# A vision tower on one core: maxima of weights, half-tile transposes, a seam between stages and a normalisation loop rearranged

## The diff under test

- The maxima of the weights over partitions are made by a transpose on TensorE, a reduction on VectorE, a diagonal, and a product with ones on TensorE; the reductions on GpSimd are gone. Those of the second group of weights are made before the first attention chunk, and the preparation steps of the token stage lie one group later from the maxima on.
- In the first stage two chunks are turned together in two halves of 64 rows, with TensorE's results written in steps of 8; ScalarE and VectorE copy straight. The turns in attention take three chunks rather than four.
- The loads of images 4 to 7 are issued ahead of most late weights.
- In the last chunk of the experts, the projections of softmax chunks 0 and 1 and the scores of chunk 0 are made; two leading steps of the softmax loop are gone, and one norm is made a step later.
- `soft_out` puts the two tile parities on the two halves of the partitions, without a wait between them; `bn_back` is two full transposes in place of eight products.
- In the last normalisation `scale_dense` comes three steps after `centre` rather than two, and bank 7 is no longer cleared ahead.

```diff
-        return [14 + t]
+        return [14, 15] if t == 0 else []
...
-    return [CHUNKS - 1 + t] if t <= 2 * CHUNKS else []
+    if t >= 2 * CHUNKS:
+        return [3 * CHUNKS - 1] if t == 2 * CHUNKS + 1 else []
+    return [CHUNKS - 1 + t]
...
+            load_late(4)
+            for g in range(GROUPS - 4):
+                sp.wait_ge(rows_done, g + 1)
+                load_images(g + 4)
+                load_late(4)
+            for g in range(GROUPS):
+                load_late(5)
+                store_tokens(g)
+                if g:
+                    load_tokens(g - 1)
...
-            def max_over_partitions(a, b):
-
-                nc.gpsimd.partition_all_reduce(wmax[:, 1, a:b], wmax[:, 0, a:b], P, bass.bass_isa.ReduceOp.max
-                                               ).then_inc(prep_pool, 1)
...
             for g in range(GROUPS):
-                if g == PREP_AT[1]:
-                    pool.wait_ge(prep_dve, PRODUCTS_MAX)
-                    max_over_partitions(0, 2)
-                if g == PREP_AT[3]:
+                norms(g - GROUPS)
+                if g == PREP_AT[4]:
                     pool.wait_ge(prep_dve, EPS_ADDED)
                     inverse_root(s12[:, :, :], s12[:, :, :]).then_inc(prep_pool, 1)
-                norms(g - GROUPS)
...
+            def x16_out_half(c, bk):
+
+                act.wait_ge(x16_turned, c + 1)
+                copy(x16all[:, c * CN:c * CN + CN], bk[:, :]).then_inc(x16_ready, 1)
...
+            def maxima(n, turned):
+
+                dve.wait_ge(max_turned, turned)
+                link(v.tensor_reduce(mcol[0:n, :], bank[6][0:n, 0:P], AX.X, ALU.max))
+                link(v.tensor_scalar(mdiag[0:n, 0:n], ident[0:n, 0:n], mcol[0:n, 0:1], None, ALU.mult))
+
+            def spread_maxima(a, b, spread):
+
+                dve.wait_ge(max_spread, spread)
+                link(v.tensor_copy(wmax[:, 1, a:b], bank[6][:, P:P + b - a]))
...
+            magnitudes(SEGS[2:])
+            maxima(len(SEGS) - 2, 2)
             att_q(Chunk(0, 0, 0, False))
+            spread_maxima(2, len(SEGS), 2)
             all_chunks(dve, attention_body)
...
             def moe_body(ck):
                 t = ck.c + CHUNKS
+                if not has(ck, 1):
+                    soft_v(Chunk(0, 0, 0, False))
                 weigh(ck, 0)
...
+                if not has(ck, 1):
+                    soft_shift(Chunk(0, 0, 0, False))
+                    soft_v(Chunk(1, 1, 1, False))
                 weigh(ck, 2)
...
-            for i in range(CHUNKS + 2):
-                if i >= 2:
-                    scale_dense(i - 2)
+            for i in range(CHUNKS + 3):
+                if i >= 3:
+                    scale_dense(i - 3)
...
+            def turn32_half(n, half, bk):
+
+                pe.wait_ge(n_scaled, n + 2)
+                wait_if(pe, x32_ready, n + half)
+                rows_ = slice(64 * half, 64 * half + 64)
+                d = bk[:, :].rearrange("p (n j) -> p j n", j=8)
+                for j in range(8):
+                    last = nc.tensor.transpose(d[:, j, :], xn[rows_, j % CT, (n + j // CT) % 4, :, :].rearrange("p c d -> p (c d)"),
+                                               ident[rows_, rows_])
                 last.then_inc(x32_turned, 1)
...
                         for e in range(4):
                             moe_up(nx, 4 * half + e)
+                    else:
+                        if half:
+                            soft_scores(c0)
+                        soft_proj((c0, c1)[half])
...
-                for t2 in (0, 1):
-                    if t2 == 1:
-                        wait_apart(pe, out_even, ck.c + 1)
-                    half = slice(64 * t2, 64 * t2 + 64)
-                    for th in (0, 1):
-                        for b in (0, 1):
-                            at = 128 * th + 64 * b
-                            t = 2 * th + t2
-                            last = fmm(bk[64 * b:64 * b + 64, 64 * t:64 * t + 64], vv[half, ck.c % 3, at:at + 64],
-                                       pT[half, at:at + 64])
-                    last.then_inc(out_even if t2 == 0 else ring_full, 1)
-
-            def clear_bank7():
-
-                mm(bank[7][:, :], ones[0:1, :], zero[:, :], start=True, stop=False, skip_group_check=True)
-
-            for i in range(-2, CHUNKS + 1):
-                if 0 <= i < CHUNKS:
+                for at in range(0, 256, 64):
+                    for t2 in (0, 1):
+                        half = slice(64 * t2, 64 * t2 + 64)
+                        last = fmm(bk[half, at:at + 64], vv[half, ck.c % 3, at:at + 64], pT[half, at:at + 64])
+                last.then_inc(ring_full, 1)
+
+            for i in range(CHUNKS + 1):
+                if i < CHUNKS:
...
-                for t in range(CT):
-                    for e2 in (0, 1):
-                        half = slice(64 * e2, 64 * e2 + 64)
-                        last = fmm(bank_of(ck, "back", "y")[half, D * t:D * t + D], yT[half, c % 2, S * t:S * t + S],
-                                   ident[half, half])
+                for th in (0, 1):
+                    last = nc.tensor.transpose(bank_of(ck, "back", "y")[:, P * th:P * th + P], yT[:, c % 2, P * th:P * th + P],
+                                               ident)
                 last.then_inc(ring_full, 1)
```

More of the change, by code:

```diff
@@ L15 @@
+import itertools
 from contextlib import ExitStack
@@ L65 @@
 PRODUCTS_MAX = 16
[L66 to L71, removed]
+MAXIMA_READY = 18
+REST_MAXIMA = 59
+REST_SPREAD = 60
+PRODUCTS_SPLIT = 27
+EPS_ADDED = 35
+FACTORS_READY = 45
+WMAX_READY = 57
+SPLIT_READY = 75
+PREP_AT = (1, 2, 3, 4, 5, 6, 7)
 LN_STEPS = (4, 9, 2, 2)
@@ L245, in plan_ring @@
                 ring.plan("up", c + 1, [(f"e{4 * half + e}", "A") for e in range(4)])
+            else:
+                if half:
+                    ring.plan("soft", 0, [("s", "V")])
+                ring.plan("soft", half, [("q", "A"), ("k", "A"), ("v", "V")])
             ring.plan("down", c, [(f"k{2 * half + k}", "V") for k in (0, 1)])
-    for i in range(-2, CHUNKS + 1):
+    for i in range(CHUNKS + 1):
         if 0 <= i + 1 < CHUNKS:
@@ L298, in vit_tower @@
         wmax = sb("wmax", [P, 2, len(SEGS)])
+        mcol = sb("mcol", [len(SEGS), 1])
+        mdiag = sb("mdiag", [len(SEGS), len(SEGS)])
         def seg(t, name):
@@ L427, in vit_tower @@
         prep_pe, prep_dve, prep_pool = sem("prep_pe"), sem("prep_dve"), sem("prep_pool")
+        max_turned, max_spread = sem("maxima_turned"), sem("maxima_spread")
         rows_copied, rows_turned = sem("rows_copied_out"), sem("rows_turned")
@@ L450, in vit_tower @@
         sm_max, sm_exp, sm_sum = sem("score_max"), sem("score_exp"), sem("score_sum")
-        sm_inv, out_even = sem("score_inverse"), sem("even_tiles_done")
+        sm_inv = sem("score_inverse")
         sm_norm = sem("score_normalised")
@@ L573, in _, with load_late @@
             load_images(3)
[L574 to L582, removed]
-                    sp.dma_start(dst, src).then_inc(s_wf, 16)
[L584 to L587, removed]
+            late_loads = iter(LATE_LOADS)
+            def load_late(n):
+                for dst, src in itertools.islice(late_loads, n):
+                    sp.dma_start(dst, src).then_inc(s_wf, 16)
+            load_late(4)
[8 more added lines that the diff above has]
+                    load_tokens(g - 1)
+            load_tokens(GROUPS - 1)
             def store_weights(b):
@@ L821, in scale @@
                     act.wait_ge(n_split, n - 3)
-                    act.wait_ge(x32_ready, min(n - 3, CHUNKS))
+                    act.wait_ge(x32_ready, min(2 * (n // 2) - 2, CHUNKS))
                 for t in range(CT):
@@ L842, in x16_out @@
                 act.wait_ge(x16_turned, n + 1)
[L843 to L847, removed]
+                copy(x16all[:, c * CN:c * CN + CN], bk[:, :].bitcast(F16)[:, 0:CN]).then_inc(x16_ready, 1)
+            def x16_out_half(c, bk):
+                act.wait_ge(x16_turned, c + 1)
+                copy(x16all[:, c * CN:c * CN + CN], bk[:, :]).then_inc(x16_ready, 1)
             copy_rows(0)
@@ L859, in _ @@
                 for n in turns_at(g - GROUPS):
-                    x16_out(n, bank[4])
+                    x16_out_half(n, bank[4])
                 norms(scales_at(g - GROUPS))
@@ L882, in attention_body @@
                         att_empty(ck, name, vbuf[:, t, :])
-                if len(turns) == 2:
-                    x16_out(turns[0], bank[6])
+                first_turns = turns and turns[0] < CHUNKS
+                if first_turns:
+                    x16_out_half(turns[0], bank[6])
                 for t in range(CT):
@@ L888, in attention_body @@
                     att_q(later(ck, 1))
-                x16_out(turns[-1], bank[6])
+                if first_turns:
+                    x16_out_half(turns[1], bank[6])
+                elif turns:
+                    x16_out(turns[0], bank[6])
```

(133 more changed lines are left out.)

8 lines of the change are left out of this document (1 added, 7 removed).

## The computation

```python
# token stage: two Haar levels give 7 maps, each resized to 8x8; 7 values per token
h = feat @ W + b                                       # [128, 64, 64]
# sigmoid attention, 8 "heads" that share one token axis
h = h + relu(sigmoid((x @ Wq)(x @ Wk)^T * 8) @ (x @ Wv) @ Wo)      # x = layernorm(h)
# mixture of experts: 8 experts, top 2, 64 -> 128 -> 64, gelu
h = h + sum_e w_e * (gelu(xn @ W1[e] + b1[e]) @ W2[e] + b2[e])     # xn = layernorm(layernorm(h))
# softmax attention of 64 by 64 tokens, one head, a linear layer,
# batch norm over all images and tokens, relu, residual inside the block
y = relu(bn(softmax(q k^T / 64) @ v @ Wl + bl)); h = h + (y + x)   # x = layernorm(h)
# dense experts: softmax gate per token from the mean over the images,
# 8 experts of three layers 64 -> 64 -> 64 -> 64
h = h + sum_e w[f, e] * (relu(relu(x @ W1 + ..) @ W2 + ..) @ Wo + ..)
```

## Where the time went without the edit

| what | value |
|---|---|
| median of 3 runs | 678.37 us (677.95 to 684.18) |
| the profiled execution's own time | 678.05 us |
| its span | 676.3 us |
| granted TensorE clock, mean | 0.854 of full |
| TensorE busy | 550.6 us (81%) |
| VectorE busy | 391.4 us (58%) |
| ScalarE busy | 398.5 us (59%) |
| GpSimd busy | 289.3 us (43%) |

### Its profile

The page is one execution under the profiler, slowest core; times in us unless marked ns, Lnnn a source line. Parts: engine busy times, 40 slices in busy tenths (PEclk is TensorE's granted clock), DMA queues, the critical chain, the costliest instruction groups (busy, mean ns, idle before and its releaser), DMA issues.

```text
span 676.3 us, 14647 instructions
## 1 busy us (share of the span) xinstructions
PE 550.6 (81%) x5451; PEld 308.7 (46%) x5451; DVE 391.4 (58%) x1094; ACT 398.5 (59%) x730; POOL 289.3 (43%) x502
## 2 busy tenths in 40 slices
PE   4573357876899999869999999769957767999996
PEld 1141126453577777323333334458735653433332
DVE  1342654466555767229788777656745562565555
ACT  2134675795688878956767777347724544355541
POOL 9304333215466655366666677642215542600000
PEclk9866755898999999979999999769955556799999
DMA  9561111000000003032243433000000000010011
GB/s 212 127 155 31 32 44 47 20 1 2 1 3 3 2 17 117 1 99 92 68 157 94 145 119 116 0 2 2 4 1 1 1 2 1 8 24 19 21 25 32
DMA packets 45718, 31.30 MB, mean 46 GB/s; under 512 B 34160, under 2 KB 35920, under 8 KB 45648
## 3 DMA queue, kind: packets, MB, share of 16 engines
q1 hardware_dynamic: 44592, 29.68, 16.2%
q0 software_dynamic: 1056, 0.68, 0.6%
HBM read 25.90 MB, written 4.46 MB: 45 GB/s over the span
## 4 chain that ended last, share of the span: by engine, by line
PE 57%; DVE 14%; ACT 10%; POOL 8%; issue 7%; SPq 3%; DMA 1%; DVEq 0%; POOLq 0%; ACTq 0%
PE bank L1549 51%; POOL rstd L642 4%; ACT x16all L793 3%; ACT arena L909 2%; PE bank L1656 2%; SPq L577 2%; ACT xn L829 1%; DVE xn L1458 1%; POOL late L725 1%; PE bank L1663 1%; PE bank L2036 1%; DVE x32all L1218 1%; POOL xcat L688 1%; DVE xn L1472 1%; DVE xn L1211 1%
## 5 line engine op out<-in xcount | busy, mean ns | idle before, releaser
L1549 PE MATMUL bank<-x16all,whi 128*128 128x512 f16 (+1 forms) x320 | 112.4, 385 | 5.5 <-ACT arena L909 2.5
L1549 PE MATMUL bank<-x16all,wlo 128*128 128x512 f16 (+1 forms) x320 | 111.1, 380 | 0.0
L793 ACT ACTIVATE x16all<-bank 128x512 f16<-128x512 f16 x64 | 68.0, 1062 | 71.9 <-PE bank L1656 71.5
L909 ACT ACTIVATE arena<-bank,b1c,wscale 128x512 f32<-128x512 f32 x128 | 90.7, 783 | 10.2 <-PE bank L1549 10.2
L725 POOL TENSOR_TENSOR late<-late 128x512 f32<-128x512 f32 x48 | 60.9, 1270 | 53.5 <-DVE late L1347 53.5
L1656 PE MATMUL bank<-ident,xcat 128*128 128x128 f16 x256 | 31.0, 258 | 52.8 <-POOL xcat L688 49.3
L1549 PE MATMUL bank<-arena,w 128*64 128x512 f32 x256 | 64.8, 621 | 4.5 <-DVE late L1347 4.3
L642 POOL TENSOR_TENSOR rstd<-rstd,minus_half 128x4 f32<-128x4 f32 x64 | 65.2, 1019 | 5.0
L1235 DVE COPY arena<-bank 128x512 f32<-128x512 f32 x80 | 52.5, 686 | 25.6 <-PE bank L1549 25.5
L688 POOL TENSOR_TENSOR xcat<-xn,xcat 128x256 f16<-128x256 f32 x64 | 43.2, 681 | 49.0 <-ACT xcat L793 49.0
L1549 PEld LDWEIGHTS bank<-x16all,whi 128*128 128x128 f16 (+1 forms) x320 | 29.7, 105 | 70.5 <-ACT arena L909 24.2
(11 more groups left out here) (225 smaller groups left out, 1043.7 us busy)
## 6 DMA issues: line engine op xcount, KB each, us to landing
stage<-expert_weights SPq DMA_DIRECT2D x128, 128.0 KB, 2.9
stage<-in_x_dram SPq DMA_DIRECT2D x8, 576.0 KB, 5.4
tokens<-late SPq DMA_DIRECT2D x8, 256.0 KB, 2.3
h<-tokens SPq DMA_DIRECT2D x8, 256.0 KB, 3.1
out_dram<-h SPq DMA_DIRECT2D x16, 128.0 KB, 2.0
arena<-in_L_ffn_W_dram SPq DMA_DIRECT2D x2, 256.0 KB
x32all<-in_L_attn_Wo_dram SPq DMA_DIRECT2D x2, 128.0 KB, 5.1
w<-in_L_ffn_W_dram POOLq DMA_DIRECT2D x1, 256.0 KB, 7.3
```

Source lines behind the costliest of these rows:

```text
L793: return nc.scalar.activation(dst, src, ACT.Copy)
L909: nc.scalar.activation(gbuf[:, ck.u, e, :], bank_of(ck, "up", f"e{e}")[:, :], ACT.Gelu, bias=b1c[:, e:e + 1], scale=scale_of(wscale, "W1") ...
L1549: return mm(out, lhsT, rhs, start=start, stop=stop)
```

## Forecast, written ahead of the run

The prediction took five places to be bound by waits rather than one full engine; savings of 6 + 14 + 9 + 3 + 15 = 47 us off 678 us gave about 631 us, range 612 to 650.

## On the chip

New time over old: 0.944, so faster.

The changed kernel takes 642.70 us, the median of 4 runs (640.39 to 645.54), against 680.75 us (677.95 to 684.18, 4 runs) for the kernel before on the same chip: a ratio of 0.944, with a 95% interval of 0.937 to 0.951. That is 38 us less.

What follows compares the result with a forecast made beforehand.

Steps and rivals of the forecast that it cites:

- the later scaling in the last normalisation: Last normalisation: scaling one step later covers nearly all of VectorE's 21.1 us wait for GpSimd's root; 6 us given back, 15 saved.
- Token stage: Before attention: 7 us credited for GpSimd's reduction, 3 us for load order, 4 us charged for uncovered preparation; net 6 us less.
- First attention chunks: Start of attention: six image-order copies shrink by 1.9 us each (11 us), maxima leave chunk 0 (3 us); 14 us less.
- Seam between experts and softmax attention: Before softmax attention: starting first projections and scores inside the last expert chunk hides about 9 us of 33 us.
- Softmax loop: Softmax attention loop: one wait fewer per chunk, 16 times an estimated 0.2 us; 3 us less.
- The way in which the time could have ended at 682 us: Whole kernel: slow stepped writes, attention delayed 20 us, root's wait moved to TensorE's half clock; about 682 us, no separate chance.

## Looking back

### Why the prediction was right, and where its terms were off

The kernel was forecast at 631 us with a range of 612 to 650; it took 642.7 us, 38 us less than before where 47 were forecast. The direction and the range held. Of five terms, one was larger than forecast, one about right and three smaller. That the sum came out 9 us short and no more is partly luck: the 9 us of the seam did not come at all, and the last normalisation made up for about half of that.

**The main cause is the later scaling in the last normalisation.** Before, in the loop over the chunks, each chunk's scaling waited for GpSimd's inverse root, and VectorE went on to the next centring only then. So VectorE and GpSimd worked in turn, 3.64 us a chunk, and VectorE stood 21.1 us idle. Scaled one step later, the root is made while VectorE centres the next chunk: VectorE waits 2.8 us. With this alone in the kernel before, the time fell from 679.2 to 661.2 us; with this alone taken out of the changed kernel it rose from 642.7 to 660.9 us. It is enough by itself and needed, 18 us of the 38. In the traces the stretch from batch norm to the end shortened by 20.1 us. The forecast had the mechanism; it took 6 us off the 21 for new waits and the longer pipeline, credited 15, and that charge was too high.

**Token stage: 6 us forecast, 0.7 us in the two traces, some 3.7 us over all traces.** The forecast credited 10 us, for GpSimd's reduction and the order of the loads, and charged 4 us for preparation that stands uncovered before attention. The step that was mis-sized is the charge. The last turn of the tokens ends at 106.8 us, where the kernel before still copied turns out at 119.8; then 13.6 us of preparation follow with nothing else to do. Of these, 8.1 us are TensorE products that the kernel before had on its chain too, 7.8 us from 103.9 to 111.8, ahead of its last turn; newly uncovered are the other 5.5 us, VectorE's copies and maxima. With those, and the 3.7 us found below, some 9 us of the 10 credited came, as an estimate. The pair of traces makes the saving look smaller than it is: products at the start that the change did not touch took 8.3 us before, at a granted clock of 0.70, and 11.2 us after, at 0.50. Over all traces, attention began at 121.1 and 124.3 us in the two traces with the old first stage, and at 116.8 to 120.4 us in the four with the new one, 3.7 us apart in the means. With the preparation one group earlier, where TensorE waited anyway, attention began at 113.8 us and the kernel took 638.4 us.

**First attention chunks: 14 us forecast, about 8 us in the traces.** The copies shrank as forecast, 2.46 to 0.60 us each, and ScalarE lost 29.7 us of work. The step that failed is that each microsecond taken from a copy on the chain is a microsecond saved. TensorE was busy 49.4 us of this stretch of 63.7 us before, so 14 us less would have left it no wait at all. After, it is busy 50.0 of 55.9 us, and of the 5.9 us of waiting that are left 4.6 are for VectorE, which scales and splits weights (4 us in the second chunk) before it empties the bank that TensorE needs. Two smaller points: the chain of before has five of the slow copies in this stretch, where the forecast counted six, and the maxima of the weights did not leave but moved ahead of attention (2.9 us).

**Seam between experts and softmax attention: 9 us forecast, none found.** With the seam put back as before the kernel took 642.5 us, 0.2 us from the changed one. The forecast had projections and scores of the next stage fill TensorE's free time in the last expert chunk. The step that failed is taking free time for room. The last chunk's expert products stand in TensorE's order behind the scores of the first softmax chunk, and those behind a copy that ScalarE makes only after a norm. So GpSimd waited 7.3 us for the operand of one of the last expert sums, against 2.5 us before; by the traces, what the fill hid at the front it gave back there.

**Softmax loop: 3 us forecast, about 4 us in its steady chunks.** The forecast took one wait out of each chunk, at an estimated 0.2 us; the loop fell from 2.68 to 2.40 us a chunk. With the softmax output and the way back from it as before, the changed kernel took 650.0 us, 7.3 us more. The rest of that lies at the loop's start and end, and its cause stays open.

The way in which the time could have ended at 682 us (slow stepped writes, late preparation that delays attention by 20 us, TensorE in the root's place) did not come. Turning one chunk in fp16 took 0.61 us on the chain of before, at the 1.2 GHz level, and a stepped half turn of as many columns 1.03 us; in fp32 both took 0.85 us. The Trainium skill, "SBUF — State Buffer", section "Door 1: The DMA port swizzle", says that any non-contiguous access to PSUM slows matmuls significantly. The fp32 turns do not agree. The fp16 turns are slower, by 0.42 us each, but they also changed from transposes to products and from fp16 to fp32 results, so they don't show that the step is the cause.

What is not shown: the changes to the token stage and to the first attention chunks were not run alone. By the two traces they gave 8.2 us up to the last expert products. Over all traces, two with the old first stage (414.2 and 417.3 us) and four with the new one (401.5 to 406.0 us), it is 11.9 us in the means; with the 4.3 and 20.1 us of the later stretches that makes 36.3 of the 38 us. How it divides among maxima, copies and the order of loads stays open.

### What to carry to other kernels

When two engines hand a small result back and forth inside a loop, and the rows show one idle for just the other's latency, move the consumer one step later: the loop can then run at the pace of its busiest engine (with the later scaling alone, GpSimd's 2.15 us a chunk) rather than at that of both in turn (3.64 us). Before time is credited to a stretch, compare it with how long the busiest engine there stands idle: it is the most that shorter waits can give. Taking latency out of a stage pays only as far as the next work does not then stand alone; look at what was hidden under the old wait. Before work is put into a seam, follow each engine's order: a product that waits for a copy of another stage holds up everything behind it.

### What the runs showed of the hardware that was not expected

Fewer matmuls on TensorE made the last normalisation no faster, and its granted clock was lower. Busy time from batch norm on (stretch, length, busy us of TensorE, its weight loads, VectorE, ScalarE and GpSimd, clock, DMA share, GB/s); first the changed kernel, with two transposes a chunk on the way back, then the same with the softmax output and the way back as before, that is, with eight small products:

```profile
487.80:529.00 41.20, 29.75 (x193) 20.18 (x194) 32.31 (x79) 26.17 (x59) 29.19 (x46) 0.58 0.01 1
```

```profile
495.50:536.00 40.50, 28.98 (x425) 23.79 (x426) 32.14 (x80) 27.34 (x61) 29.90 (x47) 0.79 0.01 2
```

With 425 matmuls the mean granted clock is 0.79, with 193 it is 0.58, that is, mostly the level of 1.2 GHz rather than 2.4. Two more kernels with the transposes show 0.58 (the preparation earlier) and 0.54 (the seam as before). The busy time is about the same. With the transposes, VectorE waits for TensorE at some chunks, all of them ones in which TensorE's eight sums took 1.1 us rather than 0.7, and the loop takes 2.46 us a chunk in the mean:

```profile
503.10 0.78 DVE L1490 SCALAR_TENSOR_TENSOR xn<-rsum,h 128x256 f32<-128x256 f32 x1 [0.78 <-PE bank L1581]
```

With the eight products the loop settles at GpSimd's 2.15 us. The kernel before had the eight products too, at 3.64 us a chunk, and a clock of 0.50 (60.7 us, TensorE busy 43.03 us); with only the scaling later and the same products the clock was 0.79 (503.4 to 545 us), so it rose with the shorter loop. I had expected the eight products to hold that loop at 2.7 to 2.8 us, from rows at the lower level; it ran at 2.15. With the transposes in the long loop, of 3.63 us, the clock was 0.50 too. Whether the kind of the matmuls or their number makes the difference in the short loop, no run here separates, and each figure is one profiled execution.
